# Splitting GpSimd's gathers around the scaling of xg, and moving VectorE's last scaled Y by one tap

**Trace summary.** The page is one execution under the profiler, slowest core; times in us unless marked ns, Lnnn a source line. Parts: engine busy times, 40 slices in busy tenths (PEclk is TensorE's granted clock), DMA queues, the critical chain, the costliest instruction groups (busy, mean ns, idle before and its releaser), DMA issues.

```text
span 3281.9 us, 56444 instructions
## 1 busy us (share of the span) xinstructions
PE 2955.1 (90%) x18444; PEld 2400.6 (73%) x18444; DVE 2761.6 (84%) x9037; ACT 1868.4 (57%) x4431; POOL 2114.2 (64%) x2397
## 2 busy tenths in 40 slices
PE   7842899999999999999999999999999999999997
PEld 4421777778777787777777777777877778777876
DVE  4996888888888888888888888888888888888885
ACT  4321565566555665556655665556655666556653
POOL 0004667776677766777677766777677766777664
PEclk9976999999999999999999999999999999999999
DMA  1002454545454454544545454544545455454542
GB/s 60 1 1 75 124 136 128 133 125 140 126 138 123 129 145 120 135 127 133 138 126 134 122 141 123 140 123 129 142 122 137 124 136 135 129 134 123 140 125 85
DMA packets 524419, 394.22 MB, mean 120 GB/s; under 512 B 245984, under 2 KB 449760, under 8 KB 524128
## 3 DMA queue, kind: packets, MB, share of 16 engines
q0 software_dynamic: 65536, 201.39, 22.7%
q1 hardware_dynamic: 458592, 189.23, 22.0%
HBM read 345.41 MB, written 45.09 MB: 119 GB/s over the span
## 4 chain that ended last, share of the span: by engine, by line
POOL 32%; PE 28%; DVE 20%; ACT 10%; issue 8%; DMA 1%; POOLq 1%; ACTq 0%; SPq 0%; DVEq 0%
POOL rows L964 16%; POOL xg L948 13%; PE ps L516 8%; DVE qkv L1193 7%; PE ps L581 4%; PE ps L550 4%; POOL rms L945 3%; PE ps L499 3%; DVE mix L1232 3%; PE ps L520 3%; PE ps L526 2%; ACT yT L781 2%; DVE RV L1382 2%; ACT z L818 2%; ACT QS L907 2%
## 5 line engine op out<-in xcount | busy, mean ns | idle before, releaser
L964 POOL DMA_INDIRECT rows<-table,idx_all x1024 | 1084.8, 1059 | 540.3 <-issue 284.4
L811 ACT ACTIVATE qkv<-qkv 128x512 f32<-128x512 f32 x256 | 161.5, 631 | 533.6 <-DVE qkv L1193 533.6
L948 POOL TENSOR_SCALAR xg<-xg,rms 128x128 f32<-128x128 f32 x520 | 416.8, 817 | 7.0
L573 PE MATMUL ps<-XT,E 128*128 128x128 f32 x3072 | 400.4, 277 | 0.0
L550 PEld LDWEIGHTS ps<-X,AT 128*128 128x128 f32 x3072 | 362.1, 192 | 35.7 <-DMA X<-whole 20.3
L1232 DVE SCALAR_TENSOR_TENSOR mix<-rows,zc,mix 128x256 f32<-128x256 f32 x896 | 386.6, 493 | 0.5 <-ACT zc L828 0.5
L550 PE MATMUL ps<-X,AT 128*128 128x128 f32 x3072 | 375.5, 275 | 1.6 <-DMA X<-whole 1.3
L573 PEld LDWEIGHTS ps<-XT,E 128*128 128x128 f32 x3072 | 368.7, 192 | 0.0
L806 ACT ACTIVATE raw<-ps 128x512 f32<-128x512 f32 x256 | 152.9, 597 | 306.2 <-PE ps L516 306.2
L1193 DVE SCALAR_TENSOR_TENSOR qkv<-raw,cwkq,qkv 128x510 f32<-128x510 f32 (+2 forms) x384 | 287.8, 749 | 38.5 <-ACT qkv L807 29.4
L956 POOL TENSOR_SCALAR gm<-cst,gn 128x128 f32<-128x128 f32 x512 | 311.7, 627 | 6.4
(11 more groups left out here) (167 smaller groups left out, 6223.2 us busy)
## 6 DMA issues: line engine op xcount, KB each, us to landing
Wvz<-wvz SPq DMA_DIRECT2D x64, 512.0 KB, 3.2
whole<-AT SPq DMA_DIRECT2D x128, 256.0 KB
X<-whole SPq DMA_DIRECT2D x128, 256.0 KB, 3.8
XT<-whole SPq DMA_DIRECT2D x128, 256.0 KB, 5.1
wo<-woh SPq DMA_DIRECT2D x65, 256.0 KB, 3.6
Wkq<-wkq SPq DMA_DIRECT2D x64, 256.0 KB, 3.9
rows<-table,idx_all POOLq DMA_INDIRECT x1024, 3.4
bk<-whole SPq DMA_DIRECT2D x64, 64.0 KB, 4.1
```

Of the source, the lines that this page charges most:

```text
L573: done = mm(ps[:, 4 + g, (a % 4) * P:(a % 4 + 1) * P], E[:, a, :], src[:, a, :], start=True, stop=True)
L948: pool.tensor_scalar(xg[:, a, :], xg[:, a, :], rms[:, a:a + 1], None, ALU.mult).then_inc(sm["y_p"], 1)
L964: pool.indirect_dma_start(rows[:, m, :], None, table[:, :], bass.IndirectOffsetOnAxis(ap=idx_all[:, f // 4, c:c + 1], axis=0)).then_inc(ga ...
```

**Old kernel.**

| what | value |
|---|---|
| time, median of 3 runs (lowest to highest) | 3285.2 us (3283.76 to 3285.37) |
| the profiled execution: its time, its span | 3284.01 us, 3281.9 us |
| busy: PE, PEld, DVE, ACT, POOL | 2955.1, 2400.6, 2761.6, 1868.4, 2114.2 us |
| chain of waits, by engine | POOL 32%, PE 28%, DVE 20%, ACT 10%, issue 8% |
| one gather issued on GpSimd (L964), x1024 | mean 1059 ns |
| one scaling of xg on GpSimd (L948), x520 | mean 817 ns |
| one product for gm on GpSimd (L956), x512 | mean 627 ns |
| one tap on VectorE (L1193) | mean 744 and 749 ns |
| norm (L989) in two passes in a row | starts at 1604.24 and 1649.80 us |
| first gather (L964) in two passes in a row | starts at 1631.25 and 1678.08 us |
| granted clock of TensorE, 1602 to 1608 us, and 1648 to 1655 us | 1.00, 0.76 |
| xg (L1156) waited for in 400 to 3200 us | 61 times |

**Reference program.**

```python
def step(state, inp):                       # gated delta rule, 32 value heads, 16 key heads, 128x128 state
    q_t, k_t, v_t, g_t, b_t = inp
    state = state * jnp.exp(g_t)[..., None, None]
    kv_mem = jnp.einsum('bhkv,bhk->bhv', state, k_t)
    delta = (v_t - kv_mem) * b_t[..., None]
    state = state + jnp.einsum('bhk,bhv->bhkv', k_t, delta)
    o = jnp.einsum('bhkv,bhk->bhv', state, q_t)
    return (state, o)
...
xg = out * jax.nn.silu(z)
y = xg * lax.rsqrt(jnp.mean(xg * xg, axis=-1, keepdims=True) + RMS_EPS) * norm_w
return y.reshape(B, S, VDIM) @ w_out
```

```python
z = jnp.einsum('btd,bthkd->bthk', h, de)
z = act(z * jax.nn.softmax(sc, axis=-1))
out = jnp.einsum('bthk,bthkd->btd', z, ue)
```

**Modification.** GpSimd issues gathers 0 and 1 of each set (four in all) ahead of `finish()`, and gathers 2 and 3 (four more) behind it; before, all eight stood ahead. On VectorE the last scaled Y stands behind one tap of the second v, where before it stood behind two.

```diff
-            def gather(f, hf):
+            def gather(f, k0, k1):
 
-                for k in range(hf * (K // 2), (hf + 1) * (K // 2)):
+                for k in range(k0, k1):
                     for s in range(2):
                         m = K * s + k
                         c = (f % 4) * 16 + m
                         pool.indirect_dma_start(rows[:, m, :], None, table[:, :],
-                                                bass.IndirectOffsetOnAxis(ap=idx_all[:, f // 4, c:c + 1], axis=0)).then_inc(gathered[hf], 16)
+                                                bass.IndirectOffsetOnAxis(ap=idx_all[:, f // 4, c:c + 1], axis=0)).then_inc(gathered[k // 4], 16)
...
-                gather(f, 0)
+                gather(f, 0, 2)
                 if n is not None:
                     finish()
+                gather(f, 2, 4)
                 pool.wait_ge(sm["ssk_v"], at("ssk_v", 2))
                 pool.tensor_tensor(norm2[nx][:, :], ss[:, :, :].rearrange("p w t -> p (w t)"), both, ALU.pow).then_inc(sm["norm_p"], 1)
                 if n is not None:
                     pool.wait_ge(sm["mix_v"], at("mix_v", 1))
-                gather(f, 1)
+                gather(f, 4, 8)
...
                 if front:
-                    for d in (1, 2):
+                    tap(3, 1)
+                if back:
+                    scaled_y(1, 0, "y1_t", "ys1_v")
+                if front:
+                    for d in (2, 3):
                         tap(3, d)
-                if back:
-                    scaled_y(1, 0, "y1_t", "ys1_v")
-                if front:
-                    tap(3, 3)
```

More of the change, by code:

```diff
@@ L1387, in one_pass @@
                 if front:
-                    for d in (1, 2):
-                        tap(3, d)
+                    tap(3, 1)
                 if back:
@@ L1392, in one_pass @@
                 if front:
-                    tap(3, 3)
+                    for d in (2, 3):
+                        tap(3, d)
                 if back:
```

**Outcome.** Faster: a run takes 2.4% less time than it did.

| | before | after |
|---|---|---|
| median time, 8 runs each on the same chips | 3285.28 us (3283.16 to 3298.69) | 3208.65 us (3200.82 to 3217.16) |
| ratio, 95% interval | | 0.976, 0.9739 to 0.978 |
| span of the profiled execution | 3281.9 us | 3202.8 us |

The change takes 76.6 us off. The forecast was 3244 us, 41 us less than before, and its range ended at 3218 us.

A forecast was written before the change was run, and what follows sets the result against it. The prediction took the chain of waits through GpSimd to bound each pass, then VectorE's elimination and the inverse's store and load. A gain of 61 x 0.68 = 41 us gave 3244 us, range 3218 to 3270 us.

The forecast's parts named there:

- The gathers leave the chain: GpSimd's chain of waits: four gathers, about 1.27 us apart, go behind the scaling; scaled xg ready some 5 us sooner.
- the wait of 0.34: VectorE's wait for the output product in the pass shown, 0.34 us; over 61 passes the gain's lower end, 21 us.
- another 0.34 for the passes at the lower clock: Rest of the 0.68 us per pass, from all passes, mean 45.9 us, coming to 45.22 us.
- The clock: Chain's passes of 45.56 and 46.83 us, mean 45.9: if all come to 45.22 us, the gain is 41 us.
- the wait of 1.91 us: TensorE's wait before the second group of transposes: lost, 128.3 us over 61 passes, but not counted as the gain.
- The strongest way to a slower kernel: Scaling of xg beside taps and expert dots stretches VectorE: 1.2 us per pass, 75 us, 3360 us; slower given 0.03.
- I count nothing: VectorE's scaled Y one tap (0.75 us) earlier: last product starts sooner, but the loaded inverse ends the wait; no gain.

**Why the prediction was right in direction and too small.**

**The gathers leave the chain: right.** The prediction had four gathers, 5 us, leave the chain through GpSimd, whose share of it went from 32% to 0%. With only GpSimd's order changed, the kernel took 3175.97 us against 3284.2 us before. That the scaled xg comes some 5 us sooner and the gain is far smaller, because VectorE and the store and load of the inverse then bind, was right too. Counted from level_E (the pass's first product, which reads the loaded inverse) it was ready 6.5 us sooner, 5.1 for the gathers and 1.4 because the eight scalings took 5.13 us in place of 6.49; VectorE's wait of 0.34 us per full-clock pass went.

**The main cause of the 76.6 us: shorter passes by 0.66 us each, and about two thirds of the low-clock passes gone.** The wait and the clock in this come from the scaled xg being ready before TensorE needs it, and VectorE's shorter work from the scaling no longer running beside the mix. Per pass, in the traces: 0.34 us is VectorE's wait for the output product; the other 0.32 us up to the store is, by difference, VectorE's own work getting shorter; 0.54 us is the clock; 0.08 us lies behind the store. That is 1.28 us, 78 us over 61 passes. The forecast had 0.68 us: the wait of 0.34, another 0.34 for the passes at the lower clock, and nothing for the rest.

**The clock: the outcome was counted, the cause was not seen, and one term was mis-sized.** The prediction let all passes come to 45.56 - 0.34 = 45.22 us, a gain of 0.68 per pass. But 45.56 us was measured between two starts of norm (1604.24 and 1649.80), and one such stretch is no fair sample: it holds 10.27 us from the store of the inverse to the next level_E, where the usual time is 9.95. From level_E to level_E a full-clock pass of the kernel before takes 45.14 us. With 45.14 the same reasoning gives 44.80 us, 1.16 per pass, 71 us, and a forecast of 3214 us. This is the step that failed most. That 44.80 lies near the measured 44.68 us is in part luck: it takes all passes at the lower clock away, and 10 of 60 stayed (0.26 us per pass), while VectorE's shorter work (0.32 us) is not in it. The prediction gave no reason why all passes should come to the shorter length. The alternation of 45.14 and 46.83 us comes from TensorE's waits of 0.19 and 1.91 us for the scaled xg: behind them the granted clock fell to half, in 27 of 58 passes (slow passes below), and each such pass took 1.7 us more up to the store. The 128.3 us that it called the wait of 1.91 us are both waits together. The cause was shown by filling the longer wait with two useless matmuls and nothing else: no slow pass was left, and the kernel took 3238.94 us in place of 3284.2.

**Contention: wrong sign.** The strongest way to a slower kernel was to be the scaling stretching VectorE at its new place, by 1.2 us per pass net; to the forecast itself this added nothing. It did the reverse: at its old place it had stretched VectorE's mix and the first steps of the elimination (outer products of 14 elements 263 ns, now 161; of 24 elements 261 ns, now 197; mix 493, now 480), and beside the taps and dots it costs less (dots 286, now 295). With six gathers ahead of the scaling in place of four, the scaling ran beside the mix again, no engine waited for it, and a full-clock pass was 0.34 us longer from level_E to the store. The kernel took 3222.85 us, but there the profile puts only a part of the difference into the passes, so its size is not shown. The row that could have told it was in the page: a scaling at 817 ns against 627 for an equal operation says that GpSimd was slowed where it stood, and two engines that slow each other both gain when they part.

**The scaled Y: "I count nothing" was wrong, and it costs.** Alone it measured 3284.63 us, no difference, but not for the reason given: TensorE then waited 0.8 us per pass for ScalarE's z, not for the loaded inverse, which in the kernel before delayed level_E in 5 of 58 passes, by at most 0.3 us, the one that was read among them. On top of the moved gathers the scaled Y takes back a quarter to a third of their gain: 3208.65 us with it, 3175.97 without (ratios 0.976 and 0.9681, intervals apart). The gathers alone thus gained 108 us, against the 41 forecast for them; the two errors have opposite signs, and without the second the forecast would have missed by 67 us in place of 35. The earlier Y makes TensorE's last product 0.8 us earlier, in front of a wait for ScalarE's z that does not move, so the idle time before level_E grows, and the clock falls there in 10 of 60 passes in place of 2 of 61. One matmul put into that wait brought the kernel to 3192.35 us and the slow passes to 4 of 60. But the clock is only 0.2 us of the 0.70 us per pass. The other 0.5, the loaded inverse arriving later, is measured in one execution of each kernel and not explained; with two more of the gathers ahead of the scaling and Y at the same place it was half of that, so the place of Y may not be its cause.

**What to carry to other kernels.**

Idle time of TensorE can be paid twice, as it was here: once as the wait, and again as the matmuls behind it at half clock; when passes of one loop alternate between two lengths, look at the granted clock right behind the longest wait, and test by filling that wait. Work that is made ready earlier in front of a wait that stays need not be neutral: here it gathered idle time in one place, and more passes fell to half clock. And size a loop's pass between the starts of the instruction that begins its chain, over many passes, not between two starts of some other instruction.

**What the runs showed of the hardware that I had not expected.**

- In the kernel before, waits of TensorE of 0.19 and 1.91 us, with 0.66 us of transposes between them, were followed by half clock in 27 of 58 passes, and the matmuls of a projection took 3.36 instead of 1.88 us. Nearly every second pass was hit, although all have the same two waits.
- Waits of up to 1.8 us at another place (before the last product, with Y behind three taps), and of up to 1.5 us for the load just behind, were followed by no such fall in 61 passes.
- GpSimd's scaling of a 128x128 tile took 653 ns beside taps and dots, 783 ns (six gathers first) and 817 ns beside the mix and the elimination; the mix took 480 ns in the changed kernel, 491 with six gathers first and 493 in the kernel before.
- The load of the inverse is not steady: from its issue to level_E's start it took 4.6 to 6.7 us in the changed kernel, and in nearly all its passes the gathers around it started at the same times.
